# Maxima rows sent from ScalarE's queue, fewer transfers, and a new placing of all steps

### Which function is being tuned?

```python
# 1: attention, 16 heads of 8 features, bias -|i-j| * 0.5**h, softmax over all 512 tokens
scores = einsum('bhid,bhjd->bhij', q, k) / sqrt(8) + alibi
out = softmax(scores) @ v                    # then the output projection
# 2: a linear layer and 8 LoRA experts of rank 8, gated by a softmax in bfloat16
result + einsum('bsr,erd,bse->bsd', x @ lora_A, lora_B, gating) * 2.0
# 3: WKV: two linear scans over time of exp(k) and exp(k) * v, gated by sigmoid(r)
den = den * td + kt;  num = num * td + kt * vt;  wkv = num / (den + 1e-8)
# 4: mixture of 8 experts, 128 -> 512 -> 128, top 2 by gate, all 8 computed
h = relu(einsum('bsd,edh->bseh', x, W1) + b1);  y = einsum('bseh,ehd->bsed', h, W2) + b2
(y * mask[..., None]).mean(axis=-2)
```

### What was edited?

`max_rows` leaves SyncE's program for ScalarE's. It becomes a step of its own in the plan, 0.41 slots behind `max_t`. One transfer now writes the row of both halves of `q_stack` (partitions 0 to 63 and 64 to 127), where two did: two transfers for a group and not four. `store_parts` stores all 16 heads in one transfer and not in two, so six for a batch and not twelve; the layout in DRAM changes to suit. The semaphore counts are halved. Besides, nearly all plan numbers are changed: preparation of each batch, the chain of layers behind attention, the stack loads of batches 1 to 4, and the one-time builds and folds.

```diff
+            add(base + HG * g + 4.7, "max_rows", b, g)
...
-                        for half in range(2):
-                            sp.dma_start(in_rows[i][half, PLACES[i][part]].rearrange("d h n -> h d n"),
-                                         qk_parts[i][HALF * half:HALF * half + HALF, part, :]
-                                         ).then_inc(S["low_stored" if part == 2 else "parts_stored"], 16)
+                        sp.dma_start(in_heads[i][PLACES[i][part]],
+                                     qk_parts[i][:, part, :]).then_inc(S["low_stored" if part == 2 else "parts_stored"], 16)
...
-            def max_rows(b, g):
-                sp.wait_ge(S["misc_free"], use("max_t", b, g) + 1)
-                for par in range(2):
-                    for k in range(2):
-                        row = HALF * par + MAX_ROW + k
-                        sp.dma_start(q_stack[row:row + 1, b % 2, 2 * g:2 * g + 2, :].rearrange("k h (i c) -> k (h i) c", c=P),
-                                     max_parts[2 * NT * par:2 * NT * par + 2 * NT, k, :]).then_inc(S["mrow"], 16)
...
+            def max_rows(b, g):
+                act.wait_ge(S["misc_free"], use("max_t", b, g) + 1)
+                for k in range(2):
+                    rows = q_stack[MAX_ROW + k:HALF + MAX_ROW + k + 1:HALF, b % 2, 2 * g:2 * g + 2, :]
+                    act.dma_start(rows.rearrange("two h (i c) -> two (h i) c", c=P), max_parts[:, k, :]
+                                 ).then_inc(S["mrow"], 16)
...
 STACKS_OF = {
     1: [
-        -10.1, -9.67, -9.41, -9.2, -6.89, -6.37, -5.4, -4.82, -4.37, -3.92, -3.75, -2],
+        -9.95, -7.37, -7.3, -7.12, -6.88, -5.99, -4.88, -3.12, -2.79, -2.3, -2.21, -1.38],
     2: [
-        -8.1, -6.92, -6.72, -5.8, -5.73, -5.08, -2.12, -1.7, -1.59, -1.4, -0.35, 0.19],
+        -5.9, -4.8, -4.8, -4.06, -3.16, -3.04, -3.01, -2.75, -2.35, -2.04, -1.77, -1.22],
```

More of the change, by code:

```diff
@@ L65 @@
 PREPARE = [
-    (-19.8, "load_x"), (-18.52, "stats_a"), (-16.04, "norm_a"), (-14.94, "ht_a"), (-14.17, "q_mm"), (-13.51, "k_mm"),
-    (-12.94, "split_rest"), (-11.5, "split_mid"), (-11.46, "split_low"), (-10.7, "store_parts"), (-9.43, "v_mm"),
+    (-21.15, "load_x"), (-19.1, "stats_a"), (-18.1, "norm_a"), (-14.19, "ht_a"), (-13.52, "q_mm"), (-12.4, "k_mm"),
+    (-12.13, "split_rest"), (-10.77, "split_mid"), (-10.57, "split_low"), (-10.48, "store_parts"), (-9.18, "v_mm"),
     (20, "load_skip")]
@@ L73 @@
     1: [
-        (-43.55, "load_x"), (-19.6, "stats_a"), (-15.6, "norm_a"), (-14.44, "ht_a"), (-14, "q_mm"), (-12.82, "k_mm"),
-        (-12.34, "split_rest"), (-11.24, "split_mid"), (-11.14, "split_low"), (-10.42, "store_parts"), (-9.6, "v_mm"),
-        (20, "load_skip")],
-    2: [
-        (-30.25, "load_x"), (-22, "stats_a"), (-20.8, "norm_a"), (-18.3, "ht_a"), (-14.75, "q_mm"), (-12.42, "k_mm"),
-        (-10.66, "split_rest"), (-9.5, "split_mid"), (-8.86, "split_low"), (-8.72, "store_parts"), (-6.24, "v_mm"),
-        (20, "load_skip")],
@@ L81 @@
-    3: [
-        (-39, "load_x"), (-29.29, "stats_a"), (-24.76, "norm_a"), (-20.81, "ht_a"), (-16.92, "q_mm"),
-        (-16.88, "k_mm"), (-13.49, "split_rest"), (-12.81, "split_mid"), (-11.96, "split_low"),
-        (-11.63, "store_parts"), (-2.11, "v_mm"), (20, "load_skip")],
-    4: [
-        (-21.15, "load_x"), (-17.95, "stats_a"), (-17.55, "norm_a"), (-15.05, "ht_a"), (-14.43, "q_mm"),
-        (-13.24, "k_mm"), (-12.37, "split_rest"), (-9.76, "split_mid"), (-9.53, "split_low"), (-8.31, "store_parts"),
-        (-7.13, "v_mm"), (20, "load_skip")]}
+        (-43.5, "load_x"), (-22.3, "stats_a"), (-17.25, "norm_a"), (-14.54, "ht_a"), (-13.79, "q_mm"),
@@ new lines @@
+        (-12.31, "k_mm"), (-12.24, "split_rest"), (-11.68, "split_mid"), (-10.88, "split_low"),
+        (-10.03, "store_parts"), (-8.26, "v_mm"), (20, "load_skip")],
+    2: [
+        (-28.3, "load_x"), (-24.2, "stats_a"), (-21.85, "norm_a"), (-19.2, "ht_a"), (-14.55, "q_mm"),
+        (-12.37, "k_mm"), (-10.72, "split_rest"), (-9.62, "split_mid"), (-9.16, "split_low"), (-7.63, "store_parts"),
+        (-5.31, "v_mm"), (20, "load_skip")],
+    3: [
+        (-37.9, "load_x"), (-29.19, "stats_a"), (-26.41, "norm_a"), (-20.06, "ht_a"), (-17.47, "q_mm"),
+        (-16.63, "k_mm"), (-15.27, "split_rest"), (-13.34, "split_mid"), (-13.05, "split_low"),
+        (-11.68, "store_parts"), (-2.58, "v_mm"), (20, "load_skip")],
@@ L89 @@
+    4: [
+        (-18.75, "load_x"), (-16.42, "stats_a"), (-14.45, "norm_a"), (-13.18, "ht_a"), (-12.81, "q_mm"),
+        (-12.01, "k_mm"), (-11.83, "split_rest"), (-10.71, "split_mid"), (-10.59, "split_low"),
+        (-10.07, "store_parts"), (-6.8, "v_mm"), (20, "load_skip")]}
 CHAIN = [
-    (23.95, "heads_all"), (24.65, "attn_mm"), (25, "res_a"), (25.7, "stats_b"), (25.8, "norm_b"), (26.65, "lora_t"),
-    (26.9, "route"), (27, "outer"), (27.8, "outer_t"), (29, "lora_mm"), (29.39, "stats_bo"), (29.85, "res_b"),
@@ L92 @@
[L92 to L95, removed]
+    (23.85, "heads_all"), (24.7, "attn_mm"), (25.15, "res_a"), (25.5, "stats_b"), (25.9, "norm_b"), (26.6, "lora_t"),
@@ new lines @@
+    (26.9, "route"), (27.2, "outer"), (27.8, "outer_t"), (28.95, "lora_mm"), (29.59, "stats_bo"), (29.8, "res_b"),
+    (30.51, "stats_c"), (31.52, "norm_c"), (33.14, "wkv_t"), (33.14, "delta"), (33.57, "mix_k"), (34.93, "wkv_k"),
+    (35, "mix_v"), (35.22, "wkv_v"), (35.62, "mix_r"), (35.82, "wkv_r"), (36.06, "wkv_num"), (36.34, "wkv_gate"),
+    (37.12, "wkv_mul"), (37.57, "wkv_out"), (38.15, "stats_co"), (38.89, "res_c"), (39.43, "stats_d"),
+    (40.17, "norm_d"), (40.95, "moe_t"), (42.38, "gate"), (42.5, "share"), (43.6, "share_t")]
@@ L96 @@
 CHAIN_OF = {
     0: [
[L98 to L102, removed]
@@ L103 @@
-        (39.74, "stats_d"), (40.02, "norm_d"), (41.27, "moe_t"), (42.17, "gate"), (42.54, "share"),
-        (42.77, "share_t")],
-    1: [
[L106 to L112, removed]
@@ L113 @@
-    7: [
[L114 to L120, removed]
+        (23.9, "heads_all"), (25.3, "attn_mm"), (26.3, "res_a"), (27.25, "stats_b"), (28.3, "norm_b"),
@@ new lines @@
+        (28.9, "lora_t"), (29.25, "route"), (29.7, "outer"), (30.11, "outer_t"), (30.26, "lora_mm"),
+        (30.65, "stats_bo"), (30.9, "res_b"), (31.09, "stats_c"), (32.15, "norm_c"), (32.4, "wkv_t"),
+        (32.66, "delta"), (33.18, "mix_k"), (33.31, "wkv_k"), (33.36, "mix_v"), (34.65, "wkv_v"), (34.67, "mix_r"),
+        (35.01, "wkv_r"), (35.2, "wkv_num"), (35.96, "wkv_gate"), (36.41, "wkv_mul"), (37.4, "wkv_out"),
+        (38.08, "stats_co"), (39.5, "res_c"), (39.82, "stats_d"), (40.2, "norm_d"), (41.62, "moe_t"), (41.74, "gate"),
@@ new lines @@
+        (42.58, "share"), (43.16, "share_t")],
+    1: [
+        (23.85, "heads_all"), (23.94, "attn_mm"), (24.37, "res_a"), (24.89, "stats_b"), (25.73, "norm_b"),
+        (26.6, "lora_t"), (26.83, "route"), (27.11, "outer"), (27.69, "outer_t"), (29.08, "lora_mm"),
+        (29.38, "stats_bo"), (29.94, "res_b"), (30.89, "stats_c"), (31.25, "norm_c"), (32.63, "wkv_t"),
+        (32.95, "delta"), (33.23, "mix_k"), (33.95, "wkv_k"), (33.97, "mix_v"), (34.24, "wkv_v"), (34.97, "mix_r"),
+        (35.37, "wkv_r"), (35.57, "wkv_num"), (35.61, "wkv_gate"), (38.16, "wkv_mul"), (38.92, "wkv_out"),
+        (39.11, "stats_co"), (39.57, "res_c"), (40.16, "stats_d"), (40.59, "norm_d"), (41.76, "moe_t"),
+        (43.24, "gate"), (43.69, "share"), (44.75, "share_t")],
@@ new lines @@
+    7: [
+        (23.85, "heads_all"), (24.05, "attn_mm"), (25.3, "res_a"), (25.85, "stats_b"), (26.35, "norm_b"),
+        (26.9, "lora_t"), (27.4, "route"), (27.7, "outer"), (28.45, "outer_t"), (28.9, "lora_mm"),
+        (30.15, "stats_bo"), (30.9, "res_b"), (31.35, "stats_c"), (31.82, "norm_c"), (32.33, "wkv_t"),
+        (33.24, "delta"), (33.75, "mix_k"), (33.9, "wkv_k"), (34.16, "mix_v"), (35.38, "wkv_v"), (35.8, "mix_r"),
+        (36.69, "wkv_r"), (37.71, "wkv_num"), (37.8, "wkv_gate"), (38.67, "wkv_mul"), (38.77, "wkv_out"),
+        (39.34, "stats_co"), (39.43, "res_c"), (40.15, "stats_d"), (41.17, "norm_d"), (42.07, "moe_t"),
+        (42.43, "gate"), (42.81, "share"), (43.34, "share_t")]}
@@ L121 @@
 SUMS = [
-    (MOE_AT + 16.36, "expert_sum"), (MOE_AT + 17.1, "yt"), (MOE_AT + 17.5, "stats_do"), (MOE_AT + 17.75, "res_d")]
+    (MOE_AT + 16.36, "expert_sum"), (MOE_AT + 16.8, "yt"), (MOE_AT + 17.4, "stats_do"), (MOE_AT + 18.5, "res_d")]
 STACK_DMAS = 2 * len(SLOTS)
@@ L126 @@
     1: [
-        -10.1, -9.67, -9.41, -9.2, -6.89, -6.37, -5.4, -4.82, -4.37, -3.92, -3.75, -2],
+        -9.95, -7.37, -7.3, -7.12, -6.88, -5.99, -4.88, -3.12, -2.79, -2.3, -2.21, -1.38],
     2: [
-        -8.1, -6.92, -6.72, -5.8, -5.73, -5.08, -2.12, -1.7, -1.59, -1.4, -0.35, 0.19],
+        -5.9, -4.8, -4.8, -4.06, -3.16, -3.04, -3.01, -2.75, -2.35, -2.04, -1.77, -1.22],
     3: [
-        -11.5, -10.1, -8.5, -8.15, -5.79, -5.35, -3.87, -3.19, -2.31, -2, -1.09, -0.18],
```

(40 more changed lines are left out.)

### Where does the old version spend its time?

The page is one execution under the profiler, slowest core; times in us unless marked ns, Lnnn a source line. Parts: engine busy times, 40 slices in busy tenths (PEclk is TensorE's granted clock), DMA queues, the critical chain, the costliest instruction groups (busy, mean ns, idle before and its releaser), DMA issues.

```text
span 1014.7 us, 13732 instructions
## 1 busy us (share of the span) xinstructions
PE 945.7 (93%) x4113; PEld 354.6 (35%) x4113; DVE 605.8 (60%) x2060; ACT 581.5 (57%) x1140; POOL 475.6 (47%) x873
## 2 busy tenths in 40 slices
PE   6987887778999999999999999999999999999996
PEld 2221231222334333333334333343233334544443
DVE  3586988995667557667577557756766634433100
ACT  4665866565656565656666575656565555444332
POOL 5144756555545355536455555536444544232210
PEclk8987999889999999999999999999999999999999
DMA  2312310112111210301131110310000110110200
GB/s 61 108 54 74 110 46 25 46 35 67 33 53 37 78 44 3 93 33 52 32 78 39 53 43 20 84 45 30 23 22 2 42 53 11 42 53 1 73 21 10
DMA packets 42305, 46.45 MB, mean 46 GB/s; under 512 B 7804, under 2 KB 31599, under 8 KB 40879
## 3 DMA queue, kind: packets, MB, share of 16 engines
q1 hardware_dynamic: 42230, 45.57, 15.9%
HBM read 37.40 MB, written 7.73 MB: 44 GB/s over the span
## 4 chain that ended last, share of the span: by engine, by line
PE 80%; DVE 10%; issue 3%; POOL 2%; DMA 2%; SPq 1%; ACT 1%; POOLq 0%; DVEq 0%; ACTq 0%
PE ps L870 77%; DVE biased L1201 5%; PE ps L881 2%; DMA q_stack<-max_parts 1%; DMA x_row<-shares 1%; PE ps L1000 1%; SPq L564 1%; DVE den L1299 0%; DVE den L1301 0%; SPq L572 0%; DVE x_res L1168 0%; PE ps L978 0%; POOL probs L687 0%; PE ps L1035 0%; ACT normed_a L797 0%
## 5 line engine op out<-in xcount | busy, mean ns | idle before, releaser
L1201 DVE CUSTOM_DVE_ANT_0 biased<-ps,band 128x512 bf16<-128x512 f32 x512 | 329.4, 684 | 190.9 <-PE ps L870 190.3
L687 POOL TENSOR_TENSOR probs<-probs,near 128x128 f32<-128x128 f32 x512 | 241.2, 479 | 277.9 <-ACT probs L784 271.0
L784 ACT ACTIVATE probs<-ps 128x512 f32<-128x512 f32 x512 | 276.2, 600 | 33.3 <-PE ps L870 32.5
L840 ACT ACTIVATE hidden<-ps 128x512 f32<-128x512 f32 x256 | 152.7, 596 | 241.0 <-PE ps L870 240.1
L870 PE MATMUL ps<-hidden,w 128*128 128x512 f32 x512 | 276.6, 622 | 0.0
L870 PE MATMUL ps<-x_share,w 128*128 128x512 f32 x512 | 264.1, 598 | 6.7 <-issue 4.7
L870 PE MATMUL ps<-k_stack,q_stack 60*128 60x512 bf16 x512 | 164.2, 395 | 20.7 <-DVE maxima L1201 20.3
L870 PE MATMUL ps<-q_stack,k_stack 62*128 62x512 bf16 x512 | 161.7, 393 | 8.1 <-DMA q_stack<-max_parts 7.2
L870 PE MATMUL ps<-probs,v_aug 128*18 128x512 f32 x1024 | 139.1, 616 | 0.8 <-POOL probs L687 0.8
L870 PEld LDWEIGHTS ps<-x_share,w 128*128 128x128 f32 x512 | 94.2, 191 | 110.5 <-issue 100.4
L698 POOL TENSOR_TENSOR x_share<-x_row,h_t_d 128x512 f32<-128x512 f32 x64 | 81.8, 1278 | 100.6 <-DMA x_row<-shares 56.1
(11 more groups left out here) (234 smaller groups left out, 920.6 us busy)
## 6 DMA issues: line engine op xcount, KB each, us to landing
x_row<-shares SPq DMA_DIRECT2D x64, 256.0 KB, 3.8
qk_parts_dram<-qk_parts SPq DMA_DIRECT2D x84, 64.0 KB
q_stack<-qk_parts_dram SPq DMA_DIRECT2D x42, 128.0 KB
k_stack<-qk_parts_dram SPq DMA_DIRECT2D x42, 128.0 KB
w<-in_w SPq DMA_DIRECT2D x16, 256.0 KB, 3.8
x_in<-in_x SPq DMA_DIRECT2D x8, 256.0 KB, 2.8
q_stack<-max_parts SPq DMA_DIRECT2D x128, 2.0 KB
x_attn<-in_x SPq DMA_DIRECT2D x8, 256.0 KB, 4.6
```

What stands on the lines that cost most here:

```text
L687: pool.tensor_tensor(block_, block_, near[:, head(g, r), :], ALU.mult).then_inc(S["near_done"], 1)
L784: act.activation(probs[:, step % 2, r, :], ps[:, bank_of_exp(UNITS * b + v), :], ACT.Exp, scale=SLOPES[head(step // NT, r)]).then_inc(S["e ...
L840: act.activation(hidden[:, n % 2, :], ps[:, bank_of_block(k), :], ACT.Relu).then_inc(S["hidden_s"], 1)
L1201: dve.tensor_tensor_reduce(biased[:, u % 4, :], ps[:, bank_of_max(UNITS * b + u), :], band[:, (NT - 1 - i) * P:(NT - 1 - i) * P + SEQ], 1. ...
```

### How long did it take before?

| | |
|---|---|
| median of 3 runs | 1017.87 us (1016.78 to 1018.51) |
| profiled execution, its own time | 1016.51 us |
| its span | 1014.7 us |
| TensorE (PE) busy | 945.7 us, 93% |
| VectorE (DVE) busy | 605.8 us, 60% |
| ScalarE (ACT) busy | 581.5 us, 57% |
| GpSimd (POOL) busy | 475.6 us, 47% |
| mean granted TensorE clock | 0.975 |
| `q_stack<-max_parts` transfers | 128, of 2.0 KB, all issued by SyncE (SP) |
| `qk_parts_dram<-qk_parts` transfers | 84 counted, of 64.0 KB, all issued by SyncE |

### What happened to the run time?

New time over old: 1.0053, so slower.

The kernel after takes 1023.67 us (median of 6 runs, 1020.49 to 1024.06) against 1017.32 us (1014.98 to 1018.51). The ratio is 1.0053, 95% interval 1.004 to 1.0067: slower by 0.5%, where 1011 us were forecast.

The account below looks back on a forecast made before the run. The prediction took TensorE to bound the steady part, so all gain had to come from the first batches: 1017.9 - 6 (wait for the rows) - 1 (clock) = 1011 us, between 1003 and 1019.

Parts of the forecast that it names:

- The queue of their own was to take 5 to 7 us off the wait for the rows.: First batches: two transfers in their own queue, no longer behind stack loads, with loads spread later, save 5 to 7 us.
- those loads spread later in the plan: First batches: stack loads placed later, named with the separate queue as removing 5 to 7 us of the wait.
- The time behind the wait: At 80 us: 7.0 us of TensorE's waits put on this one event; 6 us of gain entered in the sum.
- the 1 us that was to come back from the clock: After the wait at 80 us: 1 to 2 us of 2.5 lost to low clock return; 1 in the sum.
- Fewer stores only relieve SyncE, which isn't what TensorE waits for.: SyncE: fewer stores relieve only this engine, which TensorE doesn't wait for; no gain entered in the sum.
- ScalarE's 64 issues were put at 40 us more that fit into its idle time: ScalarE, steady stretch: 64 issues at an estimated 0.63 us, 40 us more, should fit, being busy 61.32 of 100 us.
- The forecast of 1021 us for the other side: ScalarE's wait and issues delay exps; a quarter of 40 us reaches TensorE through full PSUM banks: 1021 us; slower, chance 0.16.
- The new placing may move a few us of it either way; I count it as zero.: TensorE's 20.3 us wait for VectorE's maxima: new placing may shift it a few us either way, counted as zero.
- TensorE bounds the steady part.: Steady part: TensorE busy 98.92 of 100 us at full clock; no matmul removed, so no gain there.

### Why was the prediction wrong?

**The main cause.** The kernel got slower because the rows of maxima left SyncE's queue, where they stood ahead of the stack loads. With the wait for the rows and their issue put back on SyncE, and merged transfers, merged stores and new placing kept, the kernel took 1005.2 us against 1023.7: 18.5 us. Taken as two lots, the rest of the change gained. The new plan numbers alone, in the kernel before, gave 1010.7 us (6.7 less than 1017.4), and merging rows and stores another 5.5 us (1005.2). 18.5 - 6.7 - 5.5 = 6.3 us is the loss measured.

**The queue of their own was to take 5 to 7 us off the wait for the rows.** This is the step that failed. The wait was read rightly: at 80 us a row landed 8.01 us after its issue, behind stack loads. But it is not the queue that takes it away. With the new transfers in ScalarE's queue and the old plan numbers, the same transfer took 9.39 us; with the old transfers in SyncE's queue and the new plan numbers it took 2.79 us, and TensorE's waits for rows fell from 7.2 us to 0.7. The step named both, the queue and "those loads spread later in the plan"; at this place only the plan numbers gave anything. The time behind the wait was mis-sized too: in that run the kernel was only 2.5 us ahead of the one before at the next group of maxima (98.5 against 101.0 us), not 6, with other plan numbers changed besides.

The stack loads hold transfer engines, not only a queue, and in a second queue a row no longer goes ahead of loads issued after it. In the longest wait, of 11.5 us, no row moved for the first 7.0 us, while stack loads did, and then each row of 256 B took turns with a piece of 8 KB, 0.32 us a turn, for 4.6 us. TensorE's wait for rows went from 7.2 us to 9.7, the chain holds three such transfers of 5.5, 11.5 and 9.7 us where it held one of 8, and after the 11.5 us the granted clock was 0.50 for 2 us. So the 1 us that was to come back from the clock didn't: its mean was 0.973, and 0.975 before.

The Trainium skill, "DMA: Bandwidth & Descriptors", section "Issuing engines are not separate DMA queues", says that DMAs started from different engines interleave on the same 16 transfer engines; this trace agrees, with rows and loads alternating one by one. The same page of the Trainium skill, section "Queues, rings and completion order", puts a switch between queues at whole packets of some 9 to 17 descriptors; in the records here, once rows moved, the turn changed after each 256 B row and each 8 KB piece, and the measurement decides. What held the first row back so long isn't shown.

**A merged transfer is confined to few transfer engines.** The rows alternated in exactly two streams, 18 packets for a transfer: 16 rows and two more. The Trainium skill, "DMA: Bandwidth & Descriptors", in "Why a DMA increments its semaphore by 16 and not by 1", says that the number of engines is the largest one up to 16 that divides the size of the outermost dimension of both sides; the merged rows begin with a dimension of 2. The trace agrees, with the DMA share at 0.12 while loads and rows went on. With the rows split into four transfers in ScalarE's queue, TensorE waited 0.6 us for them and not 9.7. That isn't proof that splitting makes them come in time: the last row of the longest case still started 7.9 us after it was made (11.3 merged), and the kernel took 1036.5 us, as four issues held ScalarE and TensorE waited 13.6 us for its exps.

**"Fewer stores only relieve SyncE, which isn't what TensorE waits for."** True of the waits, but SyncE's stop for the rows also kept stores and stack loads behind them. Relieved, it issued four stack loads before the rows of the longest wait and eight after. With only a wait put back on SyncE, the rows still sent by ScalarE, the kernel took 1017.1 us, so 6.6 of the 18.5 us came back. That is a net figure, as rows and loads then started at the same moment and other rows were late (a transfer of 6.3 us in the chain). The rest is the second queue itself, and what ScalarE pays.

**ScalarE's 64 issues were put at 40 us more that fit into its idle time.** Nearly right. An issue took 0.52 us, so 33 us. With ScalarE made to wait and issue as in the kernel after, but the true rows left to SyncE, the kernel took 1008.8 us, 3 to 5 us above the one without; steady batches were no longer for it (113.4 us in both). In the early batches a little does reach TensorE. The forecast of 1021 us for the other side came near the time by luck: its cause, exps held up by ScalarE's issues, gave a third of the 18.5 us at most.

**"The new placing may move a few us of it either way; I count it as zero."** Mis-sized: it gained 6.7 us, and it took away the very wait that the new queue was to shorten. It also holds a loss: GpSimd's `x_share` moved by 0.2 slots and then ran beside VectorE's `x_attn`, whose four operations took 2.67 us and not 1.71. With that pair of numbers put back the kernel took 1017.1 us, a steady batch 112.4 us and not 113.45. The Trainium skill, "SBUF — State Buffer", section "Who interferes with whom", says that a VectorE instruction with two SBUF inputs and a GpSimd one that reads SBUF contend for a port, and one is held for the other's whole length. The trace agrees: the `x_attn` operation that met `x_share` took 1354 ns, where the median is 539, and ended 0.15 us after it.

**"TensorE bounds the steady part."** Right: 97.9 of 100 us busy. Even so the steady batch is 1.07 us longer than with `x_share` at its old place, about what `x_attn` loses.

### What carries over to other kernels?

A small urgent transfer is best put ahead of the large ones in the same queue, and not into a queue of its own: here the order within a queue was a priority, and the second queue gave it away. Before a wait is taken off an engine's program, ask what the wait held back; the transfers behind it will start earlier and collide with others. When several parts are changed at once, undo each alone: here three (placing, merged rows, merged stores) gained 12 us together and the fourth lost 18.

### What did the runs show that was not expected?

- A transfer of 4 KB took 11.5 us to land, in the second half of that time with only 0.12 of the transfer engines' time in use. The mean DMA share says nothing of the two engines that a transfer depends on.
- The last row started within 1.8 to 2.8 us of VectorE's step for merged rows in SyncE's queue, after 3.4 us for unmerged ones left alone: 64 issues of 0.52 us for 16 rows each against 128 of 0.63 for 8.
- With the old plan numbers the new transfers also lengthen steady batches (113.1 us from the second group of batch 4 to that of batch 5 and 114.8 from there to batch 6, against 112.1 before); with the new numbers they don't. Which step gives the room was not looked into.
